# Masks, first weights and gate of a recurrent kernel, done another way

## The chip, the cores and the metric

The kernel runs on one core of a Trainium2 chip. The metric is the device time of one execution in microseconds (us). Times are medians over the runs of a kernel. Beside them one execution was recorded by the hardware profiler; its rows are what this document reads. The engines are PE (TensorE: matmuls; PEld is its weight load), DVE (VectorE), ACT (ScalarE), POOL (GpSimd) and SP (SyncE, which here only issues DMAs).

## The reference

Two sequences of 4096 positions with 512 channels pass one layer. `xn` is the layer norm of `x`. On `xn` work two branches whose product is added to `x`:

```python
h = layernorm(xn) * gamma + beta
keys, queries, values = h @ Wk.T + bk, h @ Wq.T + bq, h @ Wv.T + bv     # 64, 64 and 512 wide
# per position, W starting at 0:  y = W q;  W = W - 0.01 * (W k - v) k^T
s = xn + y
xr = mu_r * xn + (1 - mu_r) * xn_prev;  xk = mu_k * xn + (1 - mu_k) * xn_prev
r = sigmoid(xr @ W_r);  k_act = relu(xk @ W_k) ** 2
out = x + s * silu(r * (k_act @ W_v))
```

## The kernel before, in words

The positions are worked in 32 tiles of 256 (two chunks of 128 positions, `J = 2`); the tiles of the two sequences alternate. The recurrence over 128 positions is turned into a triangular matrix that is inverted in six doubling levels; the state `s` goes from tile to tile of a sequence. For accuracy each matmul operand is split into a high part (`_hi`, written by ACT) and the rest (`_lo`, the difference, written by DVE or POOL), and each product is three matmuls (`split_mm`).

Every engine has its program written out by hand, in `step(t)`, and the engines meet only in semaphores. In `step(t)` PE works on tile t (`kq`, `v_half`, `k_half`, `r_half`, `kv_half`, and between them the levels of the inversion, `couple_blocks` and `double_blocks`), on the end of tile t-1 (`u_and_qs`, `s_and_y`) and on the transposes of tile t+1. Within a step the order of the calls is the order of the instructions. 28 of the tiles run in a hardware loop of two; the first three and the last are written out.

The places that the change touches in each tile:

- `sigmoid_r(t, j)` (L646, ACT) moves the gate's matmul result out of the PSUM bank that `kv_half(t, j, 0)` needs next, as a sigmoid, into `gate_r`.
- `gated_mix(t, j)` (L930, DVE) multiplies it with the result of `kv_half` in PSUM, into `g`. PE's `kq` of the next tile needs the bank of `gated_mix(t, 0)`, and its `v_half(0, 0)` that of `gated_mix(t, 1)`.
- `sigmoid_mix` (L650, ACT) and `silu` (L413, POOL) make `g * sigmoid(g)`. POOL's `output` uses it a tile later.
- `gate_mix(n, m)` and `key_mix(n, m)` (L809, DVE) add the previous position's share, four instructions of 128x256 for the whole of each. `gate_mix` lies between `gated_mix(t, 0)` and `gated_mix(t, 1)`.
- `norm_scalars` (POOL) makes mean, root and scale of a tile in tiny steps, `normalise` (DVE) uses them.

Before the first tile lie constants and weights. `weight_high(n)` on ACT and `weight_low(n)` on DVE or POOL split the five weights: 0 is `Wkq`, 1 `Wv`, 2 `Wfk` (W_k), 3 `Wr`, 4 `Wfv` (W_v). They land in buffers that are free at the start. `bias_through_beta(n)` multiplies `beta`, broadcast over 128 columns (`beta_b`), with the weights 0 and 1 on PE. `pick` and `couple` are masks over the blocks of the inversion's levels, made by POOL's `affine_select` (`keep`, L466), and `masked` (DVE) uses `couple` to cut the triangular matrix into `z`.

## Time and profile before

| | us |
|---|---|
| median of 3 runs | 1278.28 |
| lowest and highest | 1277.54, 1279.25 |
| profiled execution, its own time | 1278.23 |
| its span, first to last instruction | 1276.4 |
| busy in it: PE, DVE, POOL, ACT | 1212.9, 966.4, 703.4, 682.6 |

The span is what the rows lie in; 1.83 us of the execution's time lie around it. A busy time is the sum of an engine's instructions, whatever they wait for; PE's matmuls are pipelined and overlap, so a busy PE is not one at its peak.

### The profile page before, as it was taken

To read this page: it belongs to the slowest core of one execution; us is meant where nothing else is said; L and a number is where in the kernel's file an instruction comes from. 1 tells how busy PE (TensorE), PEld (TensorE's weight loads), DVE (VectorE), ACT (ScalarE), POOL (GpSimd) and SP (SyncE) were. 2 spreads that over 40 slices of the span, in tenths; PEclk is the share of its full clock that TensorE was granted. 3 is DMA by queue.
4 is the path that set the end of the run, shared out by engine and by line. 5 is a ranking of instruction groups with operands and counts; after the bars stand their busy time and mean duration, and the time that the engine had idled before them with its cause. 6 is when DMAs were issued, how large, how long until landed. Compare 5 with 4: busy or idle time off the path is not lost.

```text
span 1276.4 us, 21586 instructions
## 1 busy us (share of the span) xinstructions
PE 1212.9 (95%) x6994; PEld 1044.9 (82%) x6994; DVE 966.4 (76%) x1847; ACT 682.6 (53%) x1430; POOL 703.4 (55%) x734
## 2 busy tenths in 40 slices
PE   5399999999999999999999999999999999999995
PEld 3388888888888888888888888888888888888884
DVE  5558777887777887877788777788787778878752
ACT  4256555555555555655555555555555554556541
POOL 7635555556554655555565655555565546555542
PEclk9699999999999999999999999999999999999997
DMA  4100111110111111011111011111101111101000
GB/s 183 34 18 33 51 42 51 42 49 16 49 41 49 49 41 44 22 49 41 49 41 49 16 49 44 47 49 41 47 19 49 41 49 41 49 28 54 23 25 20
DMA packets 29796, 55.39 MB, mean 43 GB/s; under 512 B 2384, under 2 KB 3024, under 8 KB 29776
## 3 DMA queue, kind: packets, MB, share of 16 engines
q1 hardware_dynamic: 29344, 54.80, 11.8%
q10 hardware_dynamic: 432, 0.34, 0.1%
q8 instruction: 11, 0.18, 0.1%
q14 instruction: 9, 0.07, 0.0%
HBM read 38.35 MB, written 16.78 MB: 43 GB/s over the span
## 4 chain that ended last, share of the span: by engine, by line
PE 66%; DVE 23%; issue 6%; POOL 2%; ACT 1%; DMA 1%; DVEq 0%; POOLq 0%; ACTq 0%
PE f_ps L1059 37%; PE u_ps L1059 12%; DVE mix L809 8%; DVE act L809 4%; PE s_ps L1264 4%; PE a_ps L1059 3%; DVE g L930 3%; DVE xkT_lo L748 2%; PE f_ps L1090 2%; PE x_ps L1225 2%; DVE ypick L897 2%; PE b_ps L1059 2%; DVE s_lo L748 1%; DVE o L943 1%; PE a_ps L1220 1%
## 5 line engine op out<-in xcount | busy, mean ns | idle before, releaser
L897 DVE TENSOR_TENSOR ypick<-x_ps,pick 128x256 f32<-128x256 f32 x192 | 80.3, 418 | 166.6 <-PE x_ps L1225 166.6
L394 POOL TENSOR_TENSOR v_lo<-v,v_hi 128x512 fp32r<-128x512 f32 x64 | 96.6, 1509 | 186.6 <-ACT v_hi L515 186.6
L408 POOL TENSOR_TENSOR actT_lo<-act,actT_hi 128x512 fp32r<-128x512 f32 x64 | 91.1, 1423 | 164.5 <-ACT actT_hi L638 149.7
L809 DVE SCALAR_TENSOR_TENSOR mix<-xt,rest_mu,mix 128x256 f32<-128x256 f32 x128 | 170.7, 1374 | 0.1
L1059 PE MATMUL f_ps<-xkT_hi,wfk_lo 128*128 128x256 f32 x512 | 153.5, 300 | 8.9 <-DVE xkT_lo L748 8.2
L413 POOL TENSOR_TENSOR g<-g,gate_r 128x512 f32<-128x512 f32 x64 | 91.9, 1436 | 116.9 <-ACT gate_r L650 116.9
L1059 PE MATMUL f_ps<-xkT_hi,wfk_hi 128*128 128x256 f32 x512 | 146.2, 286 | 0.0
L1059 PE MATMUL f_ps<-xkT_lo,wfk_hi 128*128 128x256 f32 x512 | 146.2, 286 | 0.0
L418 POOL TENSOR_TENSOR o<-o,g 128x512 f32<-128x512 f32 x64 | 88.0, 1375 | 75.1 <-DVE o L943 75.1
L515 ACT ACTIVATE turn<-a_ps 128x256 f32<-128x256 f32 x192 | 73.2, 381 | 99.7 <-PE a_ps L1220 99.7
L1059 PE MATMUL f_ps<-wv_hi,xnT_lo 128*128 128x512 f32 x256 | 109.9, 429 | 11.4 <-DVE g L930 9.4
L1059 PE MATMUL f_ps<-wfv_hi,actT_lo 128*128 128x512 f32 x256 | 109.1, 426 | 4.8 <-ACT gate_r L646 4.8
L1059 PE MATMUL f_ps<-wr_hi,xrT_lo 128*128 128x512 f32 x256 | 111.4, 435 | 0.0
L515 ACT ACTIVATE u_hi<-u_ps 128x512 fp32r<-128x512 f32 x64 | 38.3, 598 | 129.2 <-PE u_ps L1059 129.2
L1059 PEld LDWEIGHTS f_ps<-xkT_hi,wfk_lo 128*128 128x128 f32 x512 | 99.3, 194 | 9.5 <-DVE xkT_lo L748 8.5
L1059 PE MATMUL f_ps<-wv_lo,xnT_hi 128*128 128x512 f32 x256 | 101.5, 397 | 0.0
L1059 PE MATMUL f_ps<-wr_lo,xrT_hi 128*128 128x512 f32 x256 | 101.3, 396 | 0.0
L1059 PE MATMUL f_ps<-wfv_lo,actT_hi 128*128 128x512 f32 x256 | 100.8, 394 | 0.0
L1059 PE MATMUL f_ps<-wv_hi,xnT_hi 128*128 128x512 f32 x256 | 100.7, 393 | 0.0
L1059 PE MATMUL f_ps<-wr_hi,xrT_hi 128*128 128x512 f32 x256 | 100.5, 393 | 0.0
L1059 PE MATMUL f_ps<-wfv_hi,actT_hi 128*128 128x512 f32 x256 | 100.2, 392 | 0.0
L1059 PEld LDWEIGHTS f_ps<-xkT_hi,wfk_hi 128*128 128x128 f32 x512 | 99.7, 195 | 0.0
(190 smaller groups left out, 3691.2 us busy)
## 6 DMA issues: line engine op xcount, KB each, us to landing
x_in<-x SPq DMA_DIRECT2D x32, 512.0 KB, 3.3
x_res<-x SPq DMA_DIRECT2D x32, 512.0 KB, 4.2
out<-o SPq DMA_DIRECT2D x64, 256.0 KB, 2.0
mix<-Wv_t SPq DMA_DIRECT2D x1, 512.0 KB, 7.7
g<-Wv_t SPq DMA_DIRECT2D x1, 512.0 KB, 9.7
act<-Wfk_t SPq DMA_DIRECT2D x1, 512.0 KB, 9.2
x_res<-Wfk_t SPq DMA_DIRECT2D x1, 512.0 KB, 10.1
gate_r<-Wr_t SPq DMA_DIRECT2D x1, 512.0 KB, 5.7
```

The costliest lines, as they stand in the source:

```text
L394: nc.gpsimd.tensor_tensor(v[t.par][1][:, j], v32, v[t.par][0][:, j].bitcast(F32), ALU.subtract).then_inc(v_lo, 1)
L408: nc.gpsimd.tensor_tensor(actT[1][:, half], act32[:, half], actT[0][:, half].bitcast(F32), ALU.subtract).then_inc(act_lo, 1)
L413: nc.gpsimd.tensor_tensor(g[:, t.par, j], g[:, t.par, j], gate_r[:, j], ALU.mult).then_inc(g_done, 1)
L418: nc.gpsimd.tensor_tensor(o[:, j], o[:, j], g[:, p.par, j], ALU.mult).then_inc(gated, 1)
L515: return nc.scalar.activation(out_, in_, ACT.Copy, **kw)
L748: return V.tensor_tensor(out_, in_, hi.bitcast(F32), ALU.subtract)
L809: last = V.scalar_tensor_tensor(own[:, c], xt[:, c, 0:TT], rest_mu[:, mu, c:c + 1], own[:, c], ALU.mult, ALU.add)
L897: V.tensor_tensor(ypick, x_ps[:, 0:C].unsqueeze(1).to_broadcast([P, 2, C]), pick[:, i - 1], ALU.mult).then_inc(picked, 1)
L930: V.tensor_tensor(g[:, t.par, j], bank(t, f"mix{j}"), gate_r[:, j], ALU.mult).then_inc(mix_ev, 1)
L1059: return nc.tensor.matmul(out_, lhsT, rhs, start=start, stop=stop)
L1090: last = nc.tensor.transpose(f[:, c * C:(c + 1) * C], xn[:, j, c * P:(c + 1) * P], ident)
L1264: last = nc.tensor.matmul(s_ps[p.par], rows[:, 2 * w * DS:2 * (w + 1) * DS], u[m], start=False, stop=False, skip_group_check=True)
```

## The change

- **Masks.** POOL selects only three triangles and the identity. ACT makes the columns of `pick` by copies (`pick_columns`), DVE makes `couple` as differences of shifted columns (`block_masks`).
- **Weights.** `Wkq` is loaded from ACT's DMA queue, the second tile's `x` after all weights. The low part of `Wfk` goes from POOL to DVE; POOL keeps `Wr` and `Wfv`, and splits them in halves. Every half has a semaphore of its own.
- **Order of the prologue.** The first normalisation needs only the root, not all of `norm_scalars`. The first `kq_copy` comes ahead of `key_part`; the second tile's statistics behind the first tile's keys; `bias_through_beta(1)`, the value bias, behind `products`; `gate_part` and the splits of `Wr` and `Wfv` move into the first step. `beta_b` now shares its memory with `z`, so `masked` waits for the value bias.
- **Gate.** ACT's `tanh_r` writes tanh(x/2), DVE's `gated_mix` makes (tanh + 1) times the mix in one instruction, ACT's `silu_mix` makes silu of half of it in place. POOL's `silu` is gone. In the step `tanh_r(t, 1)` stands ahead of `key_high(n, 1)`.

```diff
+        beta_b = z[:, 0:CC]
...
+        WEIGHTS = [(wkq, (kq32, ypick)), (wv, (stage[:, 0], stage[:, 1])), (wfk, (g[:, 0], g[:, 1])),
+                   (wr, (gate_r, o)), (wfv, (x_res[:, 0], x_res[:, 1]))]
         NW = len(WEIGHTS)
         SCALED = 2
+        LOW_BY_POOL = (3, 4)
...
-            for n, w in enumerate((Wkq_t, Wv_t, Wfk_t, Wr_t, Wfv_t)):
-                if n == 3:
-                    load_x(Tile(0, 1))
+            for n, w in ((1, Wv_t), (2, Wfk_t), (3, Wr_t), (4, Wfv_t)):
                 for h in range(2):
-                    sp.dma_start(WEIGHTS[n][1][h], w_view(w)[:, h * HC:(h + 1) * HC]).then_inc(w_ld[n], 16)
+                    sp.dma_start(WEIGHTS[n][1][h], w_view(w)[:, h * HC:(h + 1) * HC]).then_inc(w_ld[n][h], 16)
+            load_x(Tile(0, 1))
...
+            nc.gpsimd.memset(below[:, 0:C], 1.0)
+            nc.gpsimd.memset(below[:, C:2 * C], 0.0)
+            nc.gpsimd.memset(pick[:, LEVELS, 0], 1.0)
...
+                nc.gpsimd.tensor_tensor(st_tmp[:, 0], var, eps, ALU.add).then_inc(root_step, 1)
+                pool.wait_ge(root_step, n.nth(1, 1))
+                nc.gpsimd.tensor_tensor(st[:, 1], st_tmp[:, 0], power, ALU.pow).then_inc(root_done, 1)
                 nc.gpsimd.tensor_tensor(st[:, 0], mean, one, ALU.mult).then_inc(st_step, 1)
...
-            def silu(t, j):
-                pool.wait_ge(sig, t.nth(J, j + 1))
-                nc.gpsimd.tensor_tensor(g[:, t.par, j], g[:, t.par, j], gate_r[:, j], ALU.mult).then_inc(g_done, 1)
...
                 if first:
-                    weight_low(3)
+                    weight_low(3, 0)
+                    weight_low(3, 1)
                 if main:
                     v_low(t, 1)
                     at_low(t)
                 if first:
-                    weight_low(4)
+                    weight_low(4, 0)
...
-                if main:
-                    silu(t, 0)
-                    silu(t, 1)
...
             pool.wait_ge(const0, 1)
+            keep(below[:, 0:C], ALU.is_ge, 0, [[-1, C]], 1).then_inc(triangles, 1)
+            keep(pick[:, LEVELS, 0], ALU.is_ge, 0, [[1, C]], -1).then_inc(triangles, 1)
...
-            for i in range(LEVELS + 1):
-                b = 2 ** i
-                for h, m in enumerate(halves_of(couple[:, i], i)):
-                    other = (1 - h) * b
-                    keep(m, ALU.is_ge, -other, [[-2 * b, C // (2 * b)], [0, b]], 1).then_inc(couple0, 1)
-            for i in range(LEVELS + 1):
-                b = 2 ** i
-                for h, m in enumerate(halves_of(couple[:, i], i)):
-                    pool.wait_ge(couple0, 2 * i + 2)
-                    last = keep(m, ALU.is_ge, (1 - h) * b + b - 1, [[2 * b, C // (2 * b)], [0, b]], -1)
-            last.then_inc(consts, 1)
-            weight_low(2)
...
+            for h in range(2):
+                act.dma_start(WEIGHTS[0][1][h], w_view(Wkq_t)[:, h * HC:(h + 1) * HC]).then_inc(w_ld[0][h], 16)
...
+            def pick_columns():
+
+                act.wait_ge(triangles, 2)
+                upper, lower = pick[:, LEVELS, 0], below[:, 0:C]
+                for i in range(1, LEVELS + 1):
+                    halves_of = [m.rearrange("p (n h b) -> p n h b", h=2, b=2 ** i)
+                                 for m in (pick[:, i - 1, 0], lower, upper)]
+                    copy(halves_of[0][:, :, 0], halves_of[1][:, :, 0])
+                    last = copy(halves_of[0][:, :, 1], halves_of[2][:, :, 1])
+                last.then_inc(pick_first, 1)
...
-            def sigmoid_r(t, j):
+            def tanh_r(t, j):
+
                 act.wait_ge(r_mm, t.nth(J, j + 1))
                 if not (isinstance(t.pair, int) and t.off < 1):
-                    act.wait_ge(g_done, t.nth(J, 0))
-                nc.scalar.activation(gate_r[:, j], bank(t, f"r{j}"), ACT.Sigmoid).then_inc(r_ev, 1)
-
-            def sigmoid_mix(t, j):
+                    act.wait_ge(mix_ev, t.nth(J, 0))
+                nc.scalar.activation(gate_r[:, j], bank(t, f"r{j}"), ACT.Tanh, scale=0.5).then_inc(r_ev, 1)
+
+            def silu_mix(t, j):
                 act.wait_ge(mix_ev, t.nth(J, j + 1))
-                nc.scalar.activation(gate_r[:, j], g[:, t.par, j], ACT.Sigmoid).then_inc(sig, 1)
+                nc.scalar.activation(g[:, t.par, j], g[:, t.par, j], ACT.Silu, scale=0.5).then_inc(g_silu, 1)
...
+                if first:
+                    gate_part(t)
+                    weight_high(3)
+                    gate_high(t, 0)
+                    gate_high(t, 1)
...
-                    gate_high(t, 0)
-                    gate_high(t, 1)
+                    weight_high(4)
...
-                    sigmoid_r(t, 0)
+                    tanh_r(t, 0)
                     turned_blocks(t, 5)
+                if main:
+                    tanh_r(t, 1)
                 if nxt:
                     key_high(n, 1)
-                if main:
-                    sigmoid_r(t, 1)
                 if nxt:
                     gate_part(n)
                 if main:
                     turned_blocks(t, 6)
-                    sigmoid_mix(t, 0)
+                    silu_mix(t, 0)
                 if nxt:
                     gate_high(n, 0)
                     gate_high(n, 1)
                 if main:
-                    sigmoid_mix(t, 1)
-
...
+            pick_columns()
             weight_high(0)
             for j in range(J):
                 transposed(Tile(0, 0), j)
             xn_high(Tile(0, 0))
             weight_high(1)
+            kq_copy(Tile(0, 0))
             key_part(Tile(0, 0))
             weight_high(2)
-            kq_copy(Tile(0, 0))
-            weight_high(3)
-            gate_part(Tile(0, 0))
-            key_high(Tile(0, 0), 0)
-            key_high(Tile(0, 0), 1)
-            weight_high(4)
+            for m in range(2):
+                key_high(Tile(0, 0), m)
...
+            def block_masks():
+
+                V.memset(same[:, LEVELS + 1], 1.0)
+                dve.wait_ge(ident_done, 1)
+                V.tensor_copy(same[:, 0], ident)
+                dve.wait_ge(triangles, 2)
+                for i in range(1, LEVELS + 1):
+                    b = 2 ** i
+                    corner = below.rearrange("p (n b) -> p n b", b=b)[:, :, 0:1]
+                    n = C // b
+                    last = V.tensor_tensor(same[:, i].rearrange("p (n b) -> p n b", b=b),
+                                           corner[:, 0:n].to_broadcast([P, n, b]),
+                                           corner[:, 1:n + 1].to_broadcast([P, n, b]), ALU.subtract)
+                last.then_inc(same_done, 1)
+                dve.wait_ge(same_done, 1)
+                V.tensor_tensor(couple, same[:, 1:LEVELS + 2], same[:, 0:LEVELS + 1],
+                                ALU.subtract).then_inc(same_done, 1)
...
-                dve.wait_ge(st_done, n.nth(1, 1))
+                dve.wait_ge(root_done, n.nth(1, 1))
...
-                    last = V.tensor_scalar(xn[:, j], x_in[:, j], st[:, 0, j:j + 1], st[:, 1, j:j + 1],
+                    last = V.tensor_scalar(xn[:, j], x_in[:, j], mv[:, j, 0:1], st[:, 1, j:j + 1],
...
-                    dve.wait_ge(ident_done, 1)
+                    dve.wait_ge(same_done, 2)
+                    dve.wait_ge(bias_mm, 2)
...
-                V.tensor_tensor(g[:, t.par, j], bank(t, f"mix{j}"), gate_r[:, j],
-                                ALU.mult).then_inc(mix_ev, 1)
+                V.scalar_tensor_tensor(g[:, t.par, j], gate_r[:, j], 1.0, bank(t, f"mix{j}"),
+                                       ALU.add, ALU.mult).then_inc(mix_ev, 1)
...
+            block_masks()
+            dve.wait_ge(cols_ld, 16)
+            V.tensor_copy(beta_b, cols[:, 1].unsqueeze(2).to_broadcast([P, CC, P])).then_inc(beta_bc, 1)
             stats(first)
-            dve.wait_ge(cols_ld, 16)
+            normalise(first)
             V.tensor_scalar(rest_mu, cols[:, 2:4], -1.0, 1.0, ALU.mult, ALU.add).then_inc(rest_done, 1)
-            V.tensor_copy(beta_b, cols[:, 1].unsqueeze(2).to_broadcast([P, CC, P])).then_inc(beta_bc, 1)
-            dve.wait_ge(ident_done, 1)
+            first_column(first)
+            weight_low(0)
             V.tensor_copy(ident_r, ident)
             V.tensor_scalar(lastT, ident, 1.0, None, ALU.add).then_inc(pick_sum, 1)
-            normalise(first)
-            first_column(first)
-            weight_low(0)
+            xn_low(first)
+            weight_low(1)
+            dve.wait_ge(bias_ld, 32)
+            dve.wait_ge(bias_mm, 1)
+            V.tensor_tensor(bias_kq, b_ps[:, 0:KQ], bias_kq, ALU.add).then_inc(bias_add, 1)
+            dve.wait_ge(bias_add, 1)
+            kq_rows(first)
+            key_mix(first, 0)
+            key_mix(first, 1)
+            weight_low(2)
+            key_low(first, 0)
+            key_low(first, 1)
             stats(first + 1)
-            xn_low(first)
             dve.wait_ge(pick_first, 1)
             dve.wait_ge(pick_sum, 1)
             V.tensor_tensor(pick[:, :, 1], lastT.unsqueeze(1).to_broadcast([P, LEVELS + 1, C]), pick[:, :, 0],
                             ALU.subtract).then_inc(pick_sum, 1)
-            weight_low(1)
-            dve.wait_ge(bias_ld, 32)
-            for n, bias, ps in ((0, bias_kq, b_ps[:, 0:KQ]), (1, bias_v, a_ps)):
-                dve.wait_ge(bias_mm, n + 1)
-                V.tensor_tensor(bias, ps, bias, ALU.add).then_inc(bias_add, 1)
+            masked(first)
+            dve.wait_ge(bias_mm, 2)
+            V.tensor_tensor(bias_v, u_ps, bias_v, ALU.add).then_inc(bias_add, 1)
             dve.wait_ge(bias_add, 2)
             V.tensor_scalar(bias_v, bias_v, LR, None, ALU.mult).then_inc(bias_done, 1)
-            kq_rows(first)
+            dve.wait_ge(bias_done, 1)
             v_rows(first, 0)
-            key_mix(first, 0)
-            key_mix(first, 1)
-            masked(first)
-            v_rows(first, 1)
-            key_low(first, 0)
-            key_low(first, 1)
-            normalise(first + 1)
             gate_mix(first, 0)
             gate_mix(first, 1)
+            v_rows(first, 1)
+            normalise(first + 1)
...
                 if main:
                     products(t)
+                    if t.off == 0:
+                        bias_through_beta(1)
                     k_half(t, 0, 0)
...
-            bias_through_beta(0)
             for j in range(J):
                 xn_transposes(Tile(0, 0), j)
-            bias_through_beta(1)
+            bias_through_beta(0)
```

What the compiled programs hold at the places where a term of the prediction rests follows; `gate_r` is the gate, `g` the gated mix, `xkT_hi` and `xrT_hi` the high parts of the mixed inputs, `turn` the blocks of the inversion. ACT, end of a tile's step in the steady part, before:

```order
L515 ACTIVATE xkT_hi<-mix 128x512
L646 ACTIVATE gate_r<-f_ps 128x512
L515 ACTIVATE turn<-a_ps 128x256
L515 ACTIVATE xkT_hi<-mix 128x512
L646 ACTIVATE gate_r<-f_ps 128x512
L515 ACTIVATE act<-xt,cols 128x256 x4
L515 ACTIVATE turn<-a_ps 128x256
L650 ACTIVATE gate_r<-g 128x512
```

ACT, the same place of the change, here in the first tile, where its second table is loaded:

```order
L491 ACTIVATE xkT_hi<-mix 128x512
L630 ACTIVATE gate_r<-f_ps 128x512
L491 ACTIVATE turn<-a_ps 128x256
L630 ACTIVATE gate_r<-f_ps 128x512
L491 ACTIVATE xkT_hi<-mix 128x512
L491 ACTIVATE act<-xt,cols 128x256 x4
L491 ACTIVATE turn<-a_ps 128x256
L634 ACT_TABLE_LOAD
L634 ACTIVATE g<-g 128x512
L491 ACTIVATE xrT_hi<-act 128x512 x2
L634 ACTIVATE g<-g 128x512
```

The second move out of the gate's bank now stands one place earlier, ahead of the second `xkT_hi`; no later tile's rows hold an ACT_TABLE_LOAD, in either program. POOL, from the last instructions ahead of `couple` to the end of the first step, before:

```order
L378 TENSOR_TENSOR st<-st,small 128x2
L466 AFFINE_SELECT couple<-couple 128x64 x2
...
L466 AFFINE_SELECT couple<-couple 128x64 x2
L426 TENSOR_TENSOR wfk_lo<-act,wfk_hi 128x1024
L426 TENSOR_TENSOR wfk_lo<-x_res,wfk_hi 128x1024
L394 TENSOR_TENSOR v_lo<-v,v_hi 128x512
L426 TENSOR_TENSOR wr_lo<-gate_r,wr_hi 128x1024
```

POOL, the same place of the change:

```order
L382 TENSOR_TENSOR st<-st,small 128x2
L398 TENSOR_TENSOR v_lo<-v,v_hi 128x512
L425 TENSOR_TENSOR wr_lo<-gate_r,wr_hi 128x1024
L425 TENSOR_TENSOR wr_lo<-o,wr_hi 128x1024
L398 TENSOR_TENSOR v_lo<-v,v_hi 128x512
```

The 28 selections of `couple` and `Wfk`'s low part are gone from POOL. DVE, from the low part of the first tile's keys and queries (`qn`) on to the second tile's `xn`, before:

```order
L748 TENSOR_TENSOR qn<-kq,qn 128x2x64
L865 SCALAR_TENSOR_TENSOR v<-f_ps,st_keep,bias_v 128x512
L809 SCALAR_TENSOR_TENSOR mix<-xt,rest_mu,mix 128x256 x4
L880 SCALAR_TENSOR_TENSOR ypick<-a_ps,strict 128x256
...
L865 SCALAR_TENSOR_TENSOR v<-f_ps,st_keep,bias_v 128x512
L748 TENSOR_TENSOR xkT_lo<-mix,xkT_hi 128x512 x2
L784 TENSOR_SCALAR xn<-x_in,st 128x512 x2
L809 SCALAR_TENSOR_TENSOR act<-xt,rest_mu,act 128x256 x4
```

DVE, the same place of the change:

```order
L734 TENSOR_TENSOR qn<-kq,qn 128x2x64
L818 SCALAR_TENSOR_TENSOR mix<-xt,rest_mu,mix 128x256 x4
L734 TENSOR_TENSOR wfk_lo<-g,wfk_hi 128x1024 x2
L734 TENSOR_TENSOR xkT_lo<-mix,xkT_hi 128x512 x2
...
L1048 TENSOR_TENSOR pick<-turn,pick 128x7x128
L890 SCALAR_TENSOR_TENSOR ypick<-a_ps,strict 128x256
...
L874 SCALAR_TENSOR_TENSOR v<-f_ps,st_keep,bias_v 128x512
L818 SCALAR_TENSOR_TENSOR act<-xt,rest_mu,act 128x256 x4
L874 SCALAR_TENSOR_TENSOR v<-f_ps,st_keep,bias_v 128x512
L793 TENSOR_SCALAR xn<-x_in,mv,st 128x512 x2
```

The first `v` has moved from ahead of `mix` to behind `masked` (`ypick` and on), the low part of the mixed keys (`xkT_lo`) ahead of it, and `xn` behind `act`; `wfk_lo` is new on this engine, and `pick` came earlier before.

## Rows read from the trace of the kernel before

**Rows 1.** Busy time by stage; PEclk is the granted clock, 1.00 is 2.4 GHz.
```profile
64.35:86.61 22.26, 21.52 (x113) 18.95 (x114) 11.45 (x20) 15.28 (x30) 6.87 (x5) 0.88 0.00 1
161.76:199.45 37.69, 37.22 (x219) 32.19 (x219) 29.79 (x58) 20.93 (x46) 20.93 (x21) 1.00 0.12 43
```

**Rows 2.** Waits from 200 to 1250 us: total, times, longest.
```profile
PEld f_ps L1059 <- DVE g L930: 13.6, 27, 0.5
PEld f_ps L1059 <- ACT gate_r L646: 10.6, 27, 0.4
```

**Rows 3.** PE in order of time, one steady tile: start, duration, [idle before it].
```profile
608.33 0.50 PE L1059 MATMUL f_ps<-wfv_hi,actT_lo 128*128 128x512 f32 x1 [0.15 <-ACT gate_r L646]
...
613.32 0.50 PE L1059 MATMUL f_ps<-wv_hi,xnT_lo 128*128 128x512 f32 x1 [0.31 <-DVE g L930]
```

**Rows 4.** ACT in order of time, the same tile.
```profile
607.16 0.63 ACT L515 ACTIVATE xkT_hi<-mix 128x512 fp32r<-128x512 f32 x1 [1.90 <-DVE mix L809]
607.70 0.58 ACT L646 ACTIVATE gate_r<-f_ps 128x512 f32<-128x512 f32 x1
```

**Rows 5.** DVE in order of time, the same tile and the next.
```profile
609.96 2.70 DVE L809 SCALAR_TENSOR_TENSOR act<-xt,rest_mu,act 128x256 f32<-128x256 f32 x4
612.59 0.68 DVE L930 TENSOR_TENSOR g<-f_ps,gate_r 128x512 f32<-128x512 f32 x1
...
615.34 0.61 DVE L843 SCALAR_TENSOR_TENSOR kq<-f_ps,st_keep,bias_kq 128x128 f32<-128x128 f32 x2 [0.29 <-PE f_ps L1110]
...
617.54 0.74 DVE L865 SCALAR_TENSOR_TENSOR v<-f_ps,st_keep,bias_v 128x512 f32<-128x512 f32 x1
...
621.84 0.42 DVE L880 SCALAR_TENSOR_TENSOR ypick<-a_ps,strict 128x256 f32<-128x256 f32 x1
...
623.90 0.74 DVE L865 SCALAR_TENSOR_TENSOR v<-f_ps,st_keep,bias_v 128x512 f32<-128x512 f32 x1
```

**Rows 6.** Line L809 from 609.9 to 612.5: minimum, median, maximum in ns.
```profile
L809 DVE SCALAR_TENSOR_TENSOR act<-xt,rest_mu,act x4: 470/472/1512, 610.0 to 611.1; 128x256 f32<-128x256 f32 x4
```

**Rows 7.** POOL in order of time, the same tile.
```profile
610.78 1.60 POOL L413 TENSOR_TENSOR g<-g,gate_r 128x512 f32<-128x512 f32 x1 [1.89 <-ACT gate_r L650]
```

**Rows 8.** DVE in order of time, last tile.
```profile
1251.17 1.08 DVE L748 TENSOR_TENSOR tT_lo<-ypick,tT_hi 128x128 fp32r<-128x128 f32 x1 [0.73 <-ACT tT_hi L515]
```

**Rows 9.** The chain that ended last, to 66 us: start, duration, work.
```profile
4.67 1.29 DVE bn L769 x2
...
6.90 0.71 POOL st L368
...
9.50 1.22 DVE xn L784 x2
...
24.59 8.95 POOL couple L466 x28
33.54 4.63 POOL wfk_lo L426 x2
38.25 1.70 ACT act L515 x4
...
55.49 5.80 DVE act L809 x4
```

**Rows 10.** All engines in order of time, prologue.
```profile
14.17 1.06 ACT L515 ACTIVATE xnT_hi<-xt 128x1024 fp32r<-128x1024 f32 x1
...
15.87 1.88 PE L1059 MATMUL a_ps<-g,beta_b 128*128 128x512 f32 x4
...
18.17 1.19 DVE L748 TENSOR_TENSOR xnT_lo<-xt,xnT_hi 128x1024 fp32r<-128x1024 f32 x1
...
19.28 1.08 DVE L1027 TENSOR_TENSOR pick<-turn,pick 128x896 bf16<-128x896 f32 x1
...
76.92 1.28 ACT L646 ACT_TABLE_LOAD   x1
```

**Rows 11.** DMA issues to 30 us: size, us to landing.
```profile
ypick<-Wkq_t SPq DMA_DIRECT2D x1, 128.0 KB, 7.8
```

More of the change, by code:

```diff
@@ L105, in build @@
         couple = sb("couple", [P, LEVELS + 1, C], BF16)
+        same = sb("same", [P, LEVELS + 2, C], BF16)
+        below = sb("below", [P, 2 * C], BF16)
         pick = sb("pick", [P, LEVELS + 1, 2, C], BF16)
@@ L124, in build @@
         rest_mu = sb("rest_mu", [P, 2, CC])
-        beta_b = sb("beta_b", [P, CC, P])
-        kqT32 = beta_b.rearrange("p c q -> p (c q)")[:, 0:TT]
+        kqT32 = sb("kqT32", [P, TT])
+        stage = sb("stage", [P, 2, CC // 2, D])
         xnT = halves("xnT", [P, CC, TT])
@@ L174, in build @@
         bias_ld = sem("bias_ld")
-        w_ld = [sem(f"w_ld{i}") for i in range(5)]
+        w_ld = [[sem(f"w_ld{i}_{h}") for h in range(2)] for i in range(5)]
         x_ld = sem("x_ld")
@@ L182, in build @@
         pick_sum = sem("pick_sum")
+        root_step = sem("root_step")
+        root_done = sem("root_done")
         const0 = sem("const0")
         ident_done = sem("ident_done")
-        couple0 = sem("couple0")
+        triangles = sem("triangles")
+        same_done = sem("same_done")
         consts = sem("consts")
@@ L351, in _ @@
             nc.gpsimd.memset(ones, 1.0).then_inc(small_done, 1)
-            nc.gpsimd.memset(ident, 0.0)
-            nc.gpsimd.memset(strict, 1.0)
-            nc.gpsimd.memset(pick, 1.0)
-            nc.gpsimd.memset(couple, 1.0).then_inc(const0, 1)
             def norm_scalars(n):
-                steps = 7
+                steps = 5
                 mean, var = mv[:, :, 0], mv[:, :, 1]
@@ L420, in output, with weight_low @@
                 nc.gpsimd.tensor_tensor(o[:, j], o[:, j], x_res[:, p.par, j], ALU.add).then_inc(o_done, 1)
-            def weight_low(n):
-                for h in range(2):
-                    hi, lo = (half[:, h * HC:(h + 1) * HC] for half in WEIGHTS[n][0])
-                    pool.wait_ge(w_hi, n + 1)
-                    last = nc.gpsimd.tensor_tensor(lo, WEIGHTS[n][1][h], hi.bitcast(F32), ALU.subtract)
-                last.then_inc(w_lo_pool, 1)
+            def weight_low(n, h):
+                hi, lo = (half[:, h * HC:(h + 1) * HC] for half in WEIGHTS[n][0])
+                pool.wait_ge(w_hi, 2 * n + h + 1)
+                nc.gpsimd.tensor_tensor(lo, WEIGHTS[n][1][h], hi.bitcast(F32), ALU.subtract).then_inc(w_lo_pool, 1)
             def step(t, main=True, prev=True, nxt=True):
@@ L515, in copy @@
                 return nc.scalar.activation(out_, in_, ACT.Copy, **kw)
+            def pick_columns():
[7 more added lines that the diff above has]
+                last.then_inc(pick_first, 1)
             def weight_high(n):
-                act.wait_ge(w_ld[n], 32)
                 if n == 0:
                     act.wait_ge(cols_ld, 16)
-                for c in range(CC):
-                    last = copy(WEIGHTS[n][0][0][:, c], WEIGHTS[n][1][c // HC][:, c % HC],
-                                **({"scale": cols[:, 0, c:c + 1]} if n < SCALED else {}))
-                last.then_inc(w_hi, 1)
+                for h in range(2):
+                    act.wait_ge(w_ld[n][h], 16)
+                    if n < SCALED:
+                        for c in (2 * h, 2 * h + 1):
+                            last = copy(WEIGHTS[n][0][0][:, c], WEIGHTS[n][1][h][:, c % HC], scale=cols[:, 0, c:c + 1])
+                    else:
+                        last = copy(WEIGHTS[n][0][0][:, h * HC:(h + 1) * HC], WEIGHTS[n][1][h])
+                    last.then_inc(w_hi, 1)
             def transposed(n, j):
@@ L540, in key_part @@
                     act.wait_ge(xk_lo, n.nth(2, 0))
-                else:
-                    act.wait_ge(w_lo_dve, 2)
-                    act.wait_ge(bias_mm, 2)
                 for c in range(CC):
@@ L551, in gate_part @@
                     act.wait_ge(act_lo, n.nth(2, 0))
-                else:
-                    act.wait_ge(w_lo_pool, 1)
                 for c in range(CC):
@@ L581, in kq_copy @@
                     act.wait_ge(kq_back, t.nth(1, 0))
-                else:
-                    act.wait_ge(bias_mm, 2)
                 copy(kqT32, bank(t, "kq")[:, 0:TT]).then_inc(kq_copied, 1)
@@ L1073, in bias_through_beta @@
                 pe.wait_ge(beta_bc, 1)
-                pe.wait_ge(w_ld[n], 32)
-                out_ = (b_ps[:, 0:KQ], a_ps)[n]
+                out_ = (b_ps[:, 0:KQ], u_ps)[n]
+                for h in range(2):
+                    pe.wait_ge(w_ld[n][h], 16)
                 for c in range(CC):
```

75 lines of the change are left out of this document (33 added, 42 removed).

## The prediction

> **What bounds the kernel now.** I read the stages first: a tile of the steady part takes 37.69 us and PE is busy for 37.22 of them at the full clock [rows 1]. So PE's work sets the pace, and in the loop a change can only win what PE waits. Then the waits of PE: only two recur in each tile, of the weight loads for ACT's `gate_r`, 10.6 us in 27 times (0.39 each), and for DVE's `g`, 13.6 in 27 (0.50 each) [rows 2]. The reader is to see both in one tile: the pauses stand before the matmuls at 608.33 and 613.32 [rows 3]. Last the chain of the prologue, where PE hardly works: `v_half` of the second tile starts at 86.61, the end of the stage that begins at 64.35 [rows 1], and in the chain up to there stand 8.95 us of POOL's selections for `couple`, 4.63 of its low part of `Wfk`, and 5.80 for four DVE instructions [rows 9] that take 0.47 each undisturbed [rows 6]. Three sums follow: steady part, prologue, end.
>
> **Steady part, first wait.** At 607.70 ACT empties the gate's second bank, behind `xkT_hi`, for which ACT sat idle 1.90 us waiting for DVE [rows 4]. PE pauses for that bank until 608.33 [rows 3], though PE had finished the gate's product before it began the first chunk of `kv_half`. The change puts this move ahead of `xkT_hi`, into the idle 1.90 us. It is a Tanh where a Sigmoid of 0.58 stood; the trace has no Tanh or Silu, but the neighbours of this size, a Sigmoid from PSUM at 0.58 and a Copy from SBUF at 0.63 [rows 4], bound it, and three times as long it would still fit. All of the 0.39 goes; a loss cannot come of it, as `xkT_hi` is held by DVE later still.
>
> **Steady part, second wait.** `g` starts at 612.59, right behind `act`, four instructions that take 2.70 [rows 5]. Three take 0.47 and one 1.51 [rows 6]. POOL multiplies `g` by the sigmoid from 610.78 to 612.38 [rows 7]; the fourth DVE instruction starts at 611.1 and can only end at 612.6, after POOL's. So a DVE instruction with both inputs in SBUF stands still while such a POOL instruction runs. POOL's multiplication is removed, and POOL had been idle 1.89 before it [rows 7] with its next work, the next tile's `norm_scalars`, waiting for DVE statistics behind `g`: nothing takes its place. The fourth instruction gets back 1.51 - 0.47 = 1.04. Against it stands the new form of `gated_mix`: the nearest row, a scalar_tensor_tensor from PSUM of the same size, takes 0.74 against 0.68 [rows 5], 0.06 twice. `g` is then 0.92 earlier, and PE could go on at 613.32 - 0.92 = 612.40. PE itself, without either pause, is there at 613.32 - 0.50 - 0.39 = 612.43. PE decides by a hair, and a tile gains 0.89. That leaves no cover on DVE: each further 0.1 on its way counts in full.
>
> This holds for the joints behind tiles 1 to 30: 30 x 0.89 = 26.7. The lower end is 18, the first wait and 0.2 of the second, if DVE is held up elsewhere; the upper 27.6, with 0.92.
>
> **Prologue, to the first normalisation.** Before, it starts at 9.50, statistics at 4.67, the first root is ready at 6.90 + 0.71 = 7.6 [rows 9]. The change waits for the root only, which saves about 2. But DVE now makes the masks and `beta_b` first: eight instructions of 128x128, one of 128x896 and one of 128x512. No row has their bfloat16 forms. Upper bound: 0.42 each as a 128x256 one [rows 5], 1.08 as `pick` [rows 10], 0.42: 4.9, of which some 1.5 lie where DVE waited for `x` anyway: 3.4 later, normalisation at 10.9. Lower bound: half of all this, 0.9 later, 8.4. Most are half the size of their row, so the lower is nearer: I take 9.0.
>
> **To the keys.** From normalisation to the end of `xnT_hi` it took 14.17 + 1.06 - 9.50 = 5.7 [rows 9, 10], part of it PE busy with the bias that now comes later; I take 5.2, so 14.2. `xnT_lo` (1.19) started at 18.17 [rows 10], behind the second tile's statistics, which are now later: it ends at 15.4 instead of 19.4. `Wkq` must be there: its last piece took 7.8 to land [rows 11], behind `x` on SP's queue; now it is ahead of the two biases on ACT's, in parallel with `Wv`. Landing before 11 it costs nothing, and each us later counts in full. The biases land later by two pieces of 128 KB and are first wanted at 19. `kq` to `kq_rows`: in the steady tile `kq_rows` comes 2.02 behind the start of `v_half(0, 0)` [rows 3, 5], and `kq` has as many columns as that half and takes some 1.5: 3.5, at half clock up to 7; I take 4.0, 19.4.
>
> **To `k_half`.** DVE then has, one after the other: the key rows 2.2 (615.34 to 617.54 [rows 5]), `mix` 4 x 0.47 = 1.9 [rows 6], `wfk_lo` 2 x 1.19 (as `xnT_lo`), `xkT_lo` 1.2 (as many columns as `xnT_lo`), statistics 1.29 [rows 9] and two short ones, 1.6, `pick` 1.08 [rows 10]: 29.8. `masked` must also wait for the value bias, 2 x 1.88 on PE [rows 10], which follows `products`; these wait behind `mix` (23.5) for a high part and two copies of ACT, 1.5, and take 1.2, with the pauses 26.5: 30.3. This is a new wait; behind it stands all of DVE. `masked` takes 2.06 (621.84 to 623.90 [rows 5]), the bias 1.1 (two of the size of `v`, at most 1.5), `v` 0.74: 34.2. `gate_part` on ACT waits behind `v_high`: 0.6, then 1.70 [rows 9], the split of `Wr` 2 x 1.06 (as `xnT_hi` [rows 10]): 38.6, with POOL's low halves, 2.3 each (half of 4.63 [rows 9]), from 37.6 to 42.2. The last instruction of `gate_mix` is held by these, as the four were in the 5.80 of before [rows 9], and the second tile's `normalise` by them and by POOL's next, of 1.6 as in [rows 7]: the first level of the inversion comes at 44.4, `couple_blocks` and the turned blocks end at 45.4, and the split of `Wfv`, 2.1, stands ahead of the copy of `xt`, 0.6: the second part of `k_half` starts at 48.1. Before, it started at 64.35: 16.2 less. From there to 86.61 lie 22.26 us, the lower clock at their start included [rows 1], which I keep; only its one pause for the gate, 0.4, goes. Prologue: 16.6. With normalisation at 10.9 and `kq` at half clock it is 11.7; with 8.4, `kq` in 3.5 and `normalise` not held by POOL (2.0), 19.7.
>
> **Costed at nothing.** The twelve copies of `pick_columns`: ACT then waits for `Wkq`; at 0.3 each, 3.7, they would end before 9 and without that wait delay the copies of `xt` by what passes 11. The second tile's `x`, now behind all weights: its statistics come some ten us later than before, at 27.1, while the loads ahead of it are the same bytes; if they are not through by then, each us counts in full. The second table load, 1.28 [rows 10], moves from the first Sigmoid to the first Silu, behind which PE waits for nothing in that tile.
>
> **End.** In the last tile a DVE instruction of 128x128 takes 1.08 beside POOL's last multiplication [rows 8], and PE waits for it. Without that it needs less than the 0.47 of a larger one [rows 6]: 0.7 back.
>
> **Sum.** 26.7 + 16.6 + 0.7 = 44.0. The profiled execution took 1278.23, its span and 1.83 around it; the median of the runs is 0.05 higher, so nothing is to be converted: 1278.2 - 44.0 = 1234.
>
> **A rule that speaks against it.** The table load of ACT is absent from the steady tiles, of either program as compiled. The Trainium skill (ScalarE: Activation LUTs, "Table sets: the hidden batching unit") has it that functions of different sets cost a load at each switch, some 2.7 us, and lists tanh with exp and with sigmoid. By that rule a Tanh and a Silu of different sets would cost two switches in each tile, an estimate of 31 x 5.4 = 167 in all; a load of the trace is 1.28 [rows 10], without what may follow it. By the compiled rows Tanh runs on with the table that the first Silu loads, and the sum stays.
>
> **The rivals.**
> - The prologue gives less: `Wkq` lands late, or PE stays at half clock up to the value bias, or ACT's order (`v_high`, `gate_part`, splits, `xt`) makes the chain longer. For it: the granted clock is 0.88 even from 64.35 on [rows 1]. Against it: most steps have rows. Prologue 8 instead of 16.6: 1243.
> - The change doesn't do what it says in the loop: POOL's multiplication was not what held DVE, or another POOL instruction moves into its place. For it: POOL's `o` and `xnT_lo` lie in the same tile close by. Against it: the times meet [rows 5 to 7]. PE's second wait then grows by what the first frees, steady gain 0: 1261.
> - Slower: ACT loads a table ahead of the first Tanh and another ahead of the first Silu, in each tile. A load takes 1.28 [rows 10]; two of them in 31 tiles are 79, and if all of it lies on PE's way the time is 1234 + 79 = 1313. It decides from 44.0 / 31 = 1.4 a tile, more than one load, on that way. For it: `kv_half` and the next tile's `kq` both wait for ACT or what follows ACT. Against it: the compiled rows, above.
>
> **Chances.** Forecast, 1229 to 1240: 0.64. Prologue gives less, 1240 to 1252: 0.17. More than every bound, below 1229: 0.07. Loop gains nothing, about 1261: 0.07. Slower by tables: 0.03; no difference 0.02. A change of 0.2%, 2.6 us, is about what a measurement of this kernel can tell from none. Faster by more: 0.64 + 0.17 + 0.07 + 0.07 = 0.95; within 0.02; slower 0.03. The range, 1227 to 1250, holds the forecast, most of the first rival and the nearest of what lies below.
>
> **What would show it.** Period of a steady tile 36.8; no pause for ACT's gate, and at most a few hundredths for `g`; the four `act` instructions at 0.47 each; the start of the second `k_half` of tile 0 near 48, `masked` held by the value bias until about 30, `v_half` of tile 1 near 70. I am wrong if DVE's way to `g` is held in another place, so that the period stays at 37.3 or more, or if ACT's or POOL's work in tile 0 holds PE beyond 52.

## The result and the profile after

The changed kernel takes 1227.18 us (median of 4 runs, 1225.69 to 1227.22) where the kernel before took 1278.57 beside it: a ratio of 0.9596, 95% interval 0.9579 to 0.9613. That is 51.4 less; the forecast was 44.0 less, 1234. The profiled execution took 1227.22, its span is 1225.5.

To see where the 50.9 between the two spans came from, I took three stretches from the trace: the start of `v_half(0, 0)` in tile 1, the same in tile 31 (30 periods later), and the end.

| | tile 1 | tile 31 | period | from there to the end |
|---|---|---|---|---|
| before | 86.61 | 1215.24 | 37.62 | 61.2 |
| after | 69.27 | 1166.70 | 36.58 | 58.8 |
| gain (forecast) | 17.3 (16.6) | 48.5 | 30 x 1.04 = 31.2 (30 x 0.89 = 26.7) | 2.4 (0.7) |

So of the 6.9 that the forecast missed between the spans, 4.5 lie in the loop, 1.7 at the end and 0.7 in the prologue.

The stages of after, columns as in [rows 1]: the stretch that answers to 64.35 to 86.61, and one steady tile. PE is now busy for all of the period.

```profile
48.17:69.27 21.10, 20.58 (x113) 18.24 (x114) 10.16 (x18) 15.15 (x30) 8.53 (x6) 0.91 0.08 26
142.37:179.03 36.66, 36.66 (x222) 32.10 (x220) 28.75 (x58) 21.02 (x45) 18.02 (x19) 1.00 0.12 44
```

The waits of PE and its weight loads from 200 to 1180 us, all that is listed; both rows of [rows 2] are gone:

```profile
PEld b_ps L1247 <- issue: 2.4, 13, 0.2
```

PE in a steady tile of after, the places of [rows 3]. The matmul at 576.97 follows the transpose by 0.03, the one at 581.37 follows `x_ps` by 0.14:

```profile
576.94 0.27 PE L1235 MATMUL a_ps<-ident,ypick 128*128 128x128 f32 x1
576.97 0.48 PE L1073 MATMUL f_ps<-wfv_hi,actT_lo 128*128 128x512 f32 x1
577.28 0.40 PE L1073 MATMUL f_ps<-wfv_hi,actT_hi 128*128 128x512 f32 x1
...
581.23 0.39 PE L1240 MATMUL x_ps<-turn 128*128 128x128 f32 x2
581.37 0.48 PE L1073 MATMUL f_ps<-wv_hi,xnT_lo 128*128 128x512 f32 x1
581.69 0.39 PE L1073 MATMUL f_ps<-wv_hi,xnT_hi 128*128 128x512 f32 x1
...
582.85 0.38 PE L1125 MATMUL f_ps<-ident,kqT 128*128 128x128 f32 x2
583.18 0.32 PE L1247 MATMUL b_ps<-ident,ypick 128*128 128x128 f32 x1
```

ACT (answers to [rows 4]) and DVE (to [rows 5]) in the same tile: the second move, now a Tanh, lies in ACT's idle time ahead of `xkT_hi`; the four `act` take 1.66 together instead of 2.70, and `g` in its new form 0.68 as in the old.

```profile
574.19 0.59 ACT L630 ACTIVATE gate_r<-f_ps 128x512 f32<-128x512 f32 x1
576.20 0.64 ACT L491 ACTIVATE xkT_hi<-mix 128x512 fp32r<-128x512 f32 x1 [1.42 <-DVE mix L818]
```

```profile
579.00 1.66 DVE L818 SCALAR_TENSOR_TENSOR act<-xt,rest_mu,act 128x256 f32<-128x256 f32 x4
580.58 0.68 DVE L940 SCALAR_TENSOR_TENSOR g<-gate_r,f_ps 128x512 f32<-128x512 f32 x1
```

The prologue of after, all engines in order of time. The reader is to see each step of the forecast at its time, and the two long idle times of PE (5.12 and, by the late `ypick` at 43.84, one of 5.27):

```profile
8.21 1.01 DVE L793 TENSOR_SCALAR xn<-x_in,mv,st 128x512 f32<-128x512 f32 x2 [1.17 <-POOL st L371]
...
12.99 1.22 DVE L734 TENSOR_TENSOR xnT_lo<-xt,xnT_hi 128x1024 fp32r<-128x1024 f32 x1 [2.31 <-ACT xnT_hi L491]
...
19.23 0.61 DVE L852 SCALAR_TENSOR_TENSOR kq<-f_ps,st_keep,bias_kq 128x128 f32<-128x128 f32 x2 [2.07 <-issue]
...
24.76 3.60 PE L1073 MATMUL u_ps<-stage,z 128*128 128x512 f32 x8
...
28.11 1.06 DVE L1048 TENSOR_TENSOR pick<-turn,pick 128x896 bf16<-128x896 f32 x1
...
29.31 0.42 DVE L890 SCALAR_TENSOR_TENSOR ypick<-a_ps,strict 128x256 f32<-128x256 f32 x1
...
32.58 0.75 DVE L874 SCALAR_TENSOR_TENSOR v<-f_ps,st_keep,bias_v 128x512 f32<-128x512 f32 x1
...
33.48 0.55 PE L1073 MATMUL f_ps<-xkT_hi,wfk_lo 128*128 128x256 f32 x1 [5.12 <-DVE v L874]
...
35.62 3.80 DVE L818 SCALAR_TENSOR_TENSOR act<-xt,rest_mu,act 128x256 f32<-128x256 f32 x4 [2.29 <-ACT act L491]
...
40.01 3.31 DVE L793 TENSOR_SCALAR xn<-x_in,mv,st 128x512 f32<-128x512 f32 x2
...
43.84 0.41 DVE L907 TENSOR_TENSOR ypick<-x_ps,pick 128x256 f32<-128x256 f32 x1
...
48.17 0.58 PE L1073 MATMUL f_ps<-xkT_hi,wfk_lo 128*128 128x256 f32 x1 [1.57 <-ACT xt L491]
```

The end: two stretches with the same matmuls in each kernel, before and then after (columns as in [rows 1]), and DVE's `tT_lo` of after, which was 1.08 in [rows 8].

```profile
1254.34:1258.25 3.91, 2.50 (x5) 1.49 (x6) 0.69 (x1) 0.60 (x1) 0.00 (x0) 0.50 0.00 0
...
1262.82:1266.73 3.91, 2.50 (x5) 1.49 (x6) 1.08 (x2) 0.60 (x1) 2.78 (x2) 0.50 0.06 21
```

```profile
1205.02:1208.46 3.44, 2.03 (x5) 1.12 (x5) 0.69 (x1) 0.60 (x1) 0.00 (x0) 0.59 0.00 0
...
1213.03:1215.86 2.83, 1.42 (x6) 0.86 (x6) 1.09 (x2) 0.60 (x1) 2.73 (x2) 1.00 0.03 9
```

```profile
1202.65 0.29 DVE L734 TENSOR_TENSOR tT_lo<-ypick,tT_hi 128x128 fp32r<-128x128 f32 x1 [0.73 <-ACT tT_hi L491]
```

### The profile page after: what moved, and what is told of

It is laid out like the page before. It is cut to its first block, busy times and chain, and to the rows that moved or that the text cites. A ratio compares the mean times of both kernels' runs of the same rounds, so it can differ in the third digit from the quotient of the medians.

```text
span 1225.5 us, 21441 instructions
## 1 busy us (share of the span) xinstructions
PE 1191.1 (97%) x6994; PEld 1039.4 (85%) x6994; DVE 932.4 (76%) x1858; ACT 686.0 (56%) x1436; POOL 585.4 (48%) x630
## 4 chain that ended last, share of the span: by engine, by line
PE 95%; DVE 3%; ACT 1%; issue 1%; POOL 0%; POOLq 0%; DVEq 0%; ACTq 0%
PE f_ps L1073 62%; PE u_ps L1073 12%; PE a_ps L1073 5%; PE s_ps L1279 4%; PE x_ps L1240 3%; PE f_ps L1105 2%; PE a_ps L1235 2%; PE b_ps L1073 2%; PE b_ps L1207 1%; PE a_ps L1207 1%; PE b_ps L1247 1%; PE x_ps L1223 1%; PE f_ps L1125 1%; DVE act L818 0%; DVE xn L793 0%
## 5 line engine op out<-in xcount | busy, mean ns | idle before, releaser
L1073 PEld LDWEIGHTS f_ps<-xkT_lo,wfk_hi 128*128 128x128 f32 x512 | 98.6, 193 | 0.0
## 6 DMA issues: line engine op xcount, KB each, us to landing
g<-Wfk_t SPq DMA_DIRECT2D x2, 512.0 KB, 10.4
```

Source lines behind the costliest of these rows:

```text
L1073: return nc.tensor.matmul(out_, lhsT, rhs, start=start, stop=stop)
```

## Theories

**A.** The mechanisms of the forecast hold, and its pauses were read too small: PE loses more at a pause than the list of waits shows for its weight loads. The two pauses lie one behind the other, so that the first is worth nothing while the second stands. **B.** The pauses add up as the forecast took them, and the missing 6.9 lie in the prologue. **C.** POOL's multiplication is not what held DVE.

## Experiments: the loop and the prologue apart

**The order alone**, on the kernel before:

```diff
                     turned_blocks(t, 5)
+                    sigmoid_r(t, 1)
                 if nxt:
                     key_high(n, 1)
-                if main:
-                    sigmoid_r(t, 1)
```

> The kernel before with one edit: the second move out of the gate's bank (still a Sigmoid) stands ahead of the second xkT_hi; everything else is as before. Theory A, two pauses in a row: PE's first pause of a tile goes (0.42 from start to start), but g leaves DVE at the same moment as before, since POOL's multiplication still holds DVE, so the second pause grows from 0.56 to about 1.0 and the time stays within 1 us of 1278.5. Theory B, the pauses add up, as the sum of the prediction took them: 30 times 0.39, about 1267.

Measured: 1277.98, ratio 1.0005 (0.9995 to 1.0014). No gain at all. PE's wait for `gate_r` is gone from the list, and the other one has grown: from 200 to 1180 us it was 13.1 in 26 times in the kernel before (0.50 each), and is 24.1 in 26 here (0.93 each):

```profile
PEld f_ps L1058 <- DVE g L929: 24.1, 26, 0.9
```

**The gate alone**, on the kernel before: `tanh_r`, `gated_mix` and `silu_mix` as in the change, POOL's `silu` out, `key_high(n, 1)` still ahead of the second Tanh.

> The kernel before with the gate of the change alone (Tanh, scalar_tensor_tensor, Silu on ACT, no multiplication on POOL), the second Tanh still behind the second xkT_hi, the prologue of before. Theory A: the second pause goes, as PE's starts show it (0.56, and 0.03 in the matmul after it), the first stays: 30 times 0.59 is 17.7, and 2.4 at the end of the program as in the trace of the change: 1258.5. Theory B, the pause is the 0.50 of the list of waits and the end gives 0.7: 1263. Theory C, POOL's multiplication is not what held DVE: about 1278.

Measured: 1254.32, ratio 0.9821 (0.9806 to 0.9836), period 36.89: 0.73 a tile gained, more than the 0.59 and the 0.50 expected. The wait for `gate_r` stands as before (10.4, 26 times). The extra 0.14 is a third, small pause that the forecast did not have: the transpose of the finished inverse's `ypick`, which DVE writes behind the next tile's statistics. In the kernel before it starts 0.35 behind the matmul ahead of it, here 0.22 (columns as above; before, then this run):

```profile
614.83 0.38 PE L1110 MATMUL f_ps<-ident,beta_b 128*128 128x128 f32 x2
615.18 0.33 PE L1232 MATMUL b_ps<-ident,ypick 128*128 128x128 f32 x1
```

```profile
603.51 0.38 PE L1103 MATMUL f_ps<-ident,beta_b 128*128 128x128 f32 x2
603.73 0.27 PE L1225 MATMUL b_ps<-ident,ypick 128*128 128x128 f32 x1
```

**Both, with the prologue of before.**

> The kernel before with the gate and the order of the change, the prologue of before. Theory A: all the difference between forecast and time lies in the loop and the end: 30 times 1.04 is 31.2, and 2.4 at the end: 1245. Theory B, the loop gives the forecast 26.7 and 0.7, and the prologue gives the rest: 1251. With the first two runs: by theory A this gains 13 more than the gate alone, although the order alone gains nothing.

Measured: 1244.13, ratio 0.9745 (0.9731 to 0.9759); period 36.58, that of the change to the hundredth. The order, worth nothing alone, is worth 10 on top of the gate.

**The prologue alone**: the changed kernel with the gate and the order of before.

> The changed kernel with the gate and the order of before (Sigmoid, multiplication on POOL, second move behind the second xkT_hi); the prologue is the changed one. Theory A: what the trace shows up to the first steady tile, 17.3: 1261. Theory B, the prologue holds the missing 7: about 24 gained, 1255.

Measured: 1259.81, ratio 0.9865 (0.9849 to 0.988), 17.7 less; tile 1 starts at 69.98. Theory B falls: the loop and the end hold the rest (33.4 in the run above, together 51.1 of 51.4).

**The order undone in the change**, the counter-test:

```diff
-                if main:
-                    tanh_r(t, 1)
                 if nxt:
                     key_high(n, 1)
+                if main:
+                    tanh_r(t, 1)
```

> The changed kernel with one thing undone: the second Tanh stands behind the second xkT_hi again. Theory A, on top of the new gate the order is worth what the two loop runs differ by, 0.31 in a tile (0.42 less the third pause that it uncovers): 9 to 10 slower than the change, 1236.5. Theory B, the order is worth nothing, as it was alone: 1227.

Measured: 1237.92, ratio 0.9686 (0.9672 to 0.97); 10.7 slower than the change, period 36.88. The same edit gives 0 alone and 10.2 and 10.7 with the new gate: what it is worth depends on whether the second pause still stands behind the first.

## Experiments: what held DVE

**A product of POOL that nobody needs**, in the place of the old one:

```diff
+            def idle_product(t, j):
+                pool.wait_ge(g_silu, t.nth(J, j + 1))
+                nc.gpsimd.tensor_tensor(unused[:, j], g[:, t.par, j], bias_v, ALU.mult)
...
+                if main:
+                    idle_product(t, 0)
+                    idle_product(t, 1)
```

> The changed kernel with one thing added: POOL, where its two multiplications for the gate stood, multiplies g with the value bias into a buffer that nobody reads, behind the Silu. It adds work that no output uses. Theory A, a POOL product stops DVE's instructions that read both inputs from SBUF: the last of the four act instructions end 0.5 to 0.8 later, g with them, and PE's second pause is back without any data depending on POOL: 15 to 24 slower, 1242 to 1251. Theory B, what held DVE was something else of the old gate: within 1 us of 1227.

Measured: 1260.52, ratio 0.9869 (0.9854 to 0.9884); period 37.62, that of the kernel before: 33 slower than the change, more than expected. The early Tanh is still in place, but as in the order alone its gain is lost: PE's wait for `g` is 24.0 in 26 times here too. DVE, then POOL, in one tile:

```profile
592.36 2.71 DVE L826 SCALAR_TENSOR_TENSOR act<-xt,rest_mu,act 128x256 f32<-128x256 f32 x4
594.99 0.68 DVE L948 SCALAR_TENSOR_TENSOR g<-gate_r,f_ps 128x512 f32<-128x512 f32 x1
```

```profile
593.18 1.60 POOL L418 TENSOR_TENSOR unused<-g,bias_v 128x512 f32<-128x512 f32 x1 [1.89 <-ACT g L642]
```

The four `act` take 2.71 again, one of them 1.52, though no data ties them to POOL. Theory C falls.

**A copy instead of the product** (one input), behind a small product that keeps the wait:

> As the run with the added product, but POOL copies g instead (one input, the same 128x512), behind a product of 128x2 that keeps the wait for the Silu. It adds work that no output uses. Theory A, any POOL instruction of this size on SBUF stops DVE for as long as it lasts: about as slow as with the product, less what the copy is shorter. Theory B, only a POOL instruction with two inputs does: within 1 us of 1227.

Measured: 1230.38, ratio 0.9637 (0.9623 to 0.965). The period is 36.62, 1.0 more over 30 tiles; the end takes 60.7, 1.9 more, and tile 1 starts 1.3 earlier. By itself that lay nearer to theory B, but the rows show a copy that came too late: the small product needed 0.50 (0.20 elsewhere), the copy starts when the last `act` runs, and takes 0.87 where another takes 0.61. Here POOL was held up, and the four `act` took 1.66 as without it. In the last tile the copy (1202.23 to 1202.84) came first, and DVE's `tT_lo` took 0.57 instead of 0.29.

```profile
578.93 0.50 POOL L419 TENSOR_TENSOR tiny<-g,bias_v 128x2 f32<-128x2 f32 x1 [1.89 <-ACT g L644]
579.38 0.87 POOL L420 COPY unused<-g 128x512 f32<-128x512 f32 x1
```

**The copy earlier and longer**, behind `gated_mix`, again with a small product ahead of it that keeps the wait:

> The changed kernel with a POOL copy of one input and twice the length (the value bias to a 128x1024 buffer that nobody reads, in bf16), which starts behind gated_mix, not behind the Silu, so that it meets the first of the four act instructions. It adds work that no output uses. Theory A, a copy of POOL holds back DVE's instructions with both inputs in SBUF as a product does, and the copy behind the Silu cost nothing only because it came too late: the four act end about 1 later, 20 to 35 slower than the change, 1247 to 1262. Theory B, a copy holds nothing: within 3 us of 1230.

Measured: 1250.10, ratio 0.979 (0.9776 to 0.9804), period 37.37. A copy holds DVE as a product does: one of the four `act` takes 1.26 instead of 0.47, and the period is 0.79 longer than the change's. DVE, then POOL:

```profile
589.65 2.44 DVE L828 SCALAR_TENSOR_TENSOR act<-xt,rest_mu,act 128x256 f32<-128x256 f32 x4
```

```profile
590.12 1.30 POOL L420 CAST unused<-bias_v 128x1024 bf16<-128x1024 f32 x1
```

## Experiments: what is left

**The third pause**: on DVE `inverse_done(p)` ahead of `stats(n)` in each step of the change.

> The changed kernel with one swap on DVE in each tile: the factors of the finished inverse (ypick behind level 6) are picked ahead of the next tile's statistics, not behind them. Theory A, there is a third pause of PE in each tile, at the transpose of that ypick, 0.10 to 0.13 from start to start in the trace of the change: it goes, 30 times 0.1 is 3 faster, 1224. Theory B, the key rows behind the statistics are late by what is gained: within 1 us of 1227.

Measured: 1224.41, ratio 0.9585 (0.9572 to 0.9599), period 36.48: 0.10 a tile, as expected. With it the sum of the loop closes: 36.48 without a pause, and 0.42 for the first, 0.58 for the second and 0.13 for the third make 37.61 of the 37.62 of before; the change left 0.10 of the third.

**`normalise` earlier**, ahead of `gate_mix`, and `weight_high(4)` behind `transposed(n, 0)`:

> The changed kernel with two moves in the first step: the second tile's normalise on DVE stands ahead of gate_mix (DVE waits 2.29 there), and the split of Wfv on ACT stands behind the first copy of the second tile's xt. Theory A, in that stretch PE waits for DVE (normalise held by POOL's wr_lo, 3.31 for 1.0) and for ACT: the second k_half of tile 0 starts at about 43 instead of 48.2, 5 faster, 1222. Theory B, PE is then held by r_half, which waits for POOL's low half of Wr, or by the low clock: 1226 or no gain.

Measured: 1224.53, ratio 0.9583 (0.957 to 0.9596): 2.7 less than the change by the medians, 3.9 between the two spans, where 5 was expected. The second `k_half` starts at 44.50, 3.7 earlier, and tile 1 at 65.64, 3.6 earlier: `normalise` takes its 0.99 in DVE's idle time, but now a copy of 128x4 (0.16 elsewhere) stands beside POOL's `wr_lo` and takes 1.65, with the first `ypick` queued behind it. POOL, then DVE:

```profile
39.01 2.53 POOL L425 TENSOR_TENSOR wr_lo<-o,wr_hi 128x1024 fp32r<-128x1024 f32 x1
```

```profile
39.91 1.65 DVE L801 COPY carry<-xt 128x4 f32<-128x4 f32 x1
```

**The prologue reordered**: on DVE `pick` ahead of `xnT_lo`, statistics ahead of the key rows, bias and `v` and `normalise` ahead of `masked`; on PE

```diff
...
                     v_half(t, 1, 0)
+                    if t.off == 0:
+                        bias_through_beta(1)
                     kq_transposes(t, 0)
...
                     products(t)
-                    if t.off == 0:
-                        bias_through_beta(1)
```

and the low part of `Wr` from POOL to DVE, behind the second `ypick`. Besides, the second tile's `x` is loaded ahead of `Wfv`, and on ACT the first turned blocks come ahead of the second `v_high` and the split of `Wfv` behind the first `relu`.

> The changed kernel with a reordered prologue: the value bias on PE behind the third v_half, and on DVE ahead of masked; pick and the second tile's statistics in DVE's idle time before the keys; the second tile's x loaded ahead of Wfv; its normalise ahead of masked; the low part of Wr on DVE; the split of Wfv behind the first relu. Theory A, PE's pause of 5.1 before the first k_half and of 5.3 before the first level are waits for DVE's order, not for its work: the second k_half of tile 0 starts near 36 instead of 48.2, and what follows takes as long as before: 12 faster, 1215. Theory B, the time is given back where PE then waits for the split weights (Wr, Wfv): 4 to 8 faster, 1219 to 1223.

Measured: 1214.31, ratio 0.9503 (0.9491 to 0.9516), 12.9 less than the change; the second `k_half` starts at 37.59, tile 1 at 57.01. PE's two long idle times, 5.12 and 5.27 in the change, are 0.60 and 1.35 here, though DVE got more work (`Wr`'s low part). So they came from the order, and from what stood beside DVE on POOL; which of the moves gave how much is not shown. One new wait came: DVE waits for the second tile's `x` with the key rows behind it.

```profile
19.07 1.29 DVE L781 BATCH_NORM_STATS2 bn<-x_in 128x6 f32<-128x512 f32 x2 [1.92 <-DMA x_in<-x]
```

**All of it together**, `x` loaded ahead of `Wr`:

> The reordered prologue and the swap of statistics and ypick together, and the second tile's x loaded ahead of Wr too, since in the reordered prologue DVE waited 1.92 for it with the key rows queued behind. Theory A, the three are in different stretches and add up: 1214.3 less 2.8 less 1.4 is 1210. Theory B, Wr and Wfv land later and hold their splits: 1212 to 1214.

Measured: 1211.77, ratio 0.9485 (0.9472 to 0.9497), tile 1 at 55.13, period 36.48. This is the fastest version, 15.4 below the change. Of the 4.2 expected over the reordered prologue 2.5 show in the medians; between the two spans it is 5.1.

## Why the prediction was right and wrong

**First wait: right in mechanism, a little small.** ACT's second move lies in idle time and PE's pause is gone. The list of waits gave 0.39; PE's starts give 0.42.

**Second wait: right in mechanism, wrong in size; this is the step that failed.** The term 30 x 0.89 = 26.7 of the sum measured 30 x 1.04 = 31.2. The step reads "PE itself, without either pause, is there at 613.32 - 0.50 - 0.39 = 612.43". The 0.50 and 0.39 are waits of the weight load, and PE's own standstill is longer. What PE loses is read from start to start. The rows of before that I needed, beside those at 608.33 and 613.32 in [rows 3]:

```profile
607.91 0.27 PE L1220 MATMUL a_ps<-ident,ypick 128*128 128x128 f32 x1
...
608.67 0.39 PE L1059 MATMUL f_ps<-wfv_hi,actT_hi 128*128 128x512 f32 x1
...
612.62 0.39 PE L1225 MATMUL x_ps<-turn 128*128 128x128 f32 x2
...
613.66 0.40 PE L1059 MATMUL f_ps<-wv_hi,xnT_hi 128*128 128x512 f32 x1
```

First: 608.33 - 607.91 = 0.42 against 0.03 undisturbed, and the matmul after the pause takes 608.67 - 608.33 = 0.34 against 0.31: 0.42 in all. Second: 613.32 - 612.62 = 0.70 against 0.14, and 0.34 against 0.32: 0.58. With 0.03 of the third pause that is 1.03 of the 1.04 a tile. All but the third could be read before the run.

The other bound, DVE's way, was mis-sized too: the new `g` takes 0.68, not 0.74, so nothing was to be taken off the 1.04. With 607.91 laid on 576.94 (30.97 apart), `g` starts at 611.55, 1.04 earlier, and PE goes on at 612.34, 0.06 behind the 612.28 that `g` would allow. "PE decides by a hair" was right; the product on POOL shows what it means: 1.05 more for `act` on DVE (2.71 against 1.66) is 1.04 more in the period.

That the two pauses are in series the forecast had only as a rival (the second grows by what the first frees). The order alone shows it as true; it did not come to bear, since the second went too.

**Prologue: right in sum, 17.3 for 16.6.** Forecast and row: normalisation 9.0 and 8.21; end of `xnT_lo` 15.4 and 14.21; key rows 19.4 and 19.23; end of `pick` 29.8 and 29.17; end of `v` 34.2 and 33.33; first level 44.4 and 43.84; second `k_half` 48.1 and 48.17. One step was wrong without effect: `masked` was not held by the value bias, which PE ended at 28.36; it follows `pick`. The steps fit less well one by one than in sum, and in part that is luck: DVE was 1.2 early at the end of `xnT_lo`, but from there to the key rows it took 5.0 instead of 4.0, as PE's `kq` took 2.73 (14.27 to 17.00) instead of some 1.5; and the 2.2 for the key rows contained two `tT_lo` of the inverse, without which they take 1.8. The remainder is the stretch after 48.17, 21.10 against the 21.86 kept; its granted clock is 0.91 instead of 0.88.

**End: 0.79 as forecast (0.7), and 1.6 of clock.** `tT_lo` went from 1.08 to 0.29. The two stretches shown went from 3.91 to 3.44 and to 2.83, the second at a granted clock of 1.00 instead of 0.50. PE's pause ahead of them was shorter, but that the change brings it for good is not shown: the reordered prologue, with the same end, needs 60.4 there, the change 58.8. In the eight traces without work on POOL in that place the end took 58.0 to 60.6, in the four with a product 61.2. How much of the 1.6 is luck stays open.

**The rivals.** "More than every bound, below 1229" (0.07) is what came, and not the 1229 to 1240 that had 0.64. "Loop gains nothing" fell, but its price was about right: with a product on POOL the time is 1260.52, for the 1261 given. "Slower by tables" fell: of ACT's table loads the trace of after has two, none in a later tile. The Trainium skill (ScalarE: Activation LUTs, "Table sets: the hidden batching unit") has it that each switch between sets costs a load; in the first tile one load stands between the last Tanh and the first Silu (65.86), behind it none between the two in any tile, so by that rule the set loaded there holds both.

## What to carry to other kernels

Read what a pause costs the bound engine from start to start, against the same place where nothing waits, and add the slower first instruction after it; the list of waits of the weight loads was too small at both pauses here. Pauses of one chain that lie one behind the other are tested together and apart, in both directions: alone the first may be worth nothing. When an off-path engine shares something with one on the path, its idle work is not free, so look at what runs beside the instruction that is longer than its neighbours. Whether it costs anything depends on who waits: in the steady tile of the change two `mix` still take 3.53 (572.64) beside POOL's `xnT_lo` and `o`, and PE, busy throughout, loses nothing by it.
